# A row that marks continued runs: loaded broadcast from memory instead of compared per pair of tiles, with attribute columns written by GpSimd

### What does this kernel compute?

```python
edge_index = jnp.stack([src, dst])
x = _layernorm(x + _L0_gnn_ref(x, edge_attr_16, edge_attr_4, ...))   # messages, softmax over edges of a node, sum
x = _layernorm(x + _L1_gnn_ref(x, node_vec1, edge_attr_4, edge_attr_8, ...))
x = _layernorm(x + _L2_gnn_ref(x, node_vec1, edge_attr_16, edge_attr_4, ...))
x = _layernorm(x + _L3_gnn_ref(x, edge_index, edge_attr_4, edge_attr_16, ...))

# in each layer, with its own mid
out[n] = sum(mid[e] for e with dst[e] == n)      # segment_sum
```

### Which lines change?

The stage of the softmax (soften0) now also compares the row of destinations once, for all 200 tiles, and stores the result as a table IND of one row. In each of the four later stages `ind` is filled by a broadcast DMA from IND, issued by SyncE, and VectorE compares only `eq`. The attribute columns of the stored rows (sixteen small operations an iteration in update0, four copies in conv) are written by GpSimd ahead of its norm factors.

```diff
@@ soften0
+                sp.dma_start(before[:, :, :], tiles[:, :, 0:1], allow_slow_non_contiguous=True).then_inc(row_in, 16)
+                sp.dma_start(row[:, :, :], d["dst_row"][0:1, 1:E_pad + 1]
+                             .rearrange("o (t k e) -> (o t) k e", k=2, e=P)).then_inc(row_in, 16)
+                sp.wait_ge(same_done, 1)
+                sp.dma_start(d["IND"].rearrange("o (t k e) -> (o t) k e", k=2, e=P), same[:, :, :]).then_inc(stored, 16)
...
+                dve.wait_ge(row_in, 32)
+                dve.tensor_tensor(same[:, :, :], row[:, :, :], before[:, :, :].to_broadcast([NT // 2, 2, P]),
+                                  ALU.is_equal).then_inc(same_done, 1)
@@ class Runs
-        eng.tensor_tensor(self.eq[b][:, :, :], rows, dst_col.to_broadcast([P, PAIR, P]), ALU.is_equal)
-        eng.tensor_tensor(self.ind[b][:, :, :], rows, before_.to_broadcast([P, PAIR, P]),
-                          ALU.is_equal).then_inc(self.done[b], 1)
+    def load_carried(self, sp, d, at, b):
+        sp.dma_start(self.ind[b][:, :, :].rearrange("p k e -> p (k e)"), d["IND"][0:1, bass.ds(at, PAIR * P)]
+                     .partition_broadcast(P)).then_inc(self.carried[b], 16)
+    def same(self, eng, b, dst_col):
+        return eng.tensor_tensor(self.eq[b][:, :, :], self.rows(b), dst_col.to_broadcast([P, PAIR, P]), ALU.is_equal)
@@ update0, SyncE
+                def carries(i):
+                    for b in range(PLACES):
+                        free_apart(sp, g_done[b], i, passed)
+                        runs.load_carried(sp, d, pos(i, b), b)
                 def late(i):
                     for b in range(PLACES):
                         free(sp, x1_v[b], i)
+                        free_apart(sp, pre_done[b], i, passed)
...
                     messages(i)
+                    carries(i)
                     early(i + 1)
                     stores(i - 1)
                     late(i)
@@ update0, GpSimd (the same operations leave VectorE's update)
+                def attributes(i):
+                    n = i + 1
+                    for b in range(PLACES):
+                        free(pool, stored[b], 16 * i)
+                        apart(pool, x_in[b], 32 * n, passed)
+                        own = x0[b][:, :, C:C + 1]
+                        pool.tensor_tensor(ar[b][:, :, :], own, share[b][:, :, 4:5], ALU.mult).then_inc(ar_done[b], 1)
+                        pool.tensor_copy(x1[b][:, :, C:C + 1], own)
+                        pool.tensor_tensor(x1[b][:, :, C + 1:C + 2], own, own, ALU.mult)
+                        apart(pool, ar_done[b], n, passed)
+                        pool.tensor_tensor(x1[b][:, :, C + 2:C + 3], ar[b][:, :, :], ar[b][:, :, :],
+                                           ALU.mult).then_inc(x1_v[b], 1)
@@ update0, conv and conv3, VectorE
                         dve.wait_ge(seg_done[b], n)
+                        dve.wait_ge(runs.carried[b], 16 * n)
@@ conv, SyncE
                         runs.load(sp, d, at, b, in_[b])
+                        runs.load_carried(sp, d, at, b)
...
                         free(sp, xo_v[b], i)
+                        free_apart(sp, pre_done[b], i, passed)
@@ conv, GpSimd (the copy leaves VectorE's update)
+                def last(i):
+                    for b in range(PLACES):
+                        free(pool, stored[b], 16 * i)
+                        apart(pool, xd_in[b], 16 * i + 16, passed)
+                        pool.tensor_copy(xo[b][:, :, C:ROW], xd[b][:, :, C:ROW]).then_inc(xo_v[b], 1)
+                    norm.pool_factors(pool, i, xo_s, w["half"][:, :, 0:PAIR])
@@ conv3, VectorE
-                        free(dve, g_done[b], i)
+                        free(dve, seg_done[b], i)
```

More of the change, by code:

```diff
@@ L114, in staged_late, with free_apart @@
     tail(iters - 1)
+def free_apart(eng, sem, value, passed):
+    if not (isinstance(value, int) and value == 0):
+        apart(eng, sem, value, passed)
 def ready(eng, sems, i, b):
@@ L1855, in soften0 @@
         v, stored = A.sem("v"), A.sem("stored")
+        row, before, same = A.sb("row", [NT // 2, 2, P], I32), A.sb("before", [NT // 2, 2, 1], I32), A.sb("same", [NT // 2, 2, P])
+        row_in, same_done = A.sem("row_in"), A.sem("same_done")
+        assert NT % 2 == 0 and NT // 2 <= P
         with nc.Block() as block:
@@ L1865, in _ @@
                                      .rearrange("o (c e) -> (o c) e", e=CH)).then_inc(in_, 16)
+                tiles = d["dst_row"][0:1, 0:E_pad].rearrange("o (t k e) -> (o t) k e", k=2, e=P)
+                sp.dma_start(before[:, :, :], tiles[:, :, 0:1], allow_slow_non_contiguous=True).then_inc(row_in, 16)
[3 more added lines that the diff above has]
+                sp.dma_start(d["IND"].rearrange("o (t k e) -> (o t) k e", k=2, e=P), same[:, :, :]).then_inc(stored, 16)
                 sp.wait_ge(al_out, 2)
                 sp.dma_start(d["AL"], al[:, :, :, :].rearrange("p c k h -> p (c k h)")).then_inc(stored, 16)
-                sp.wait_ge(stored, 16)
+                sp.wait_ge(stored, 32)
             @block.vector
@@ L1971, in __init__, with rows @@
     def __init__(self, A):
-        self.row = A.sbs("row", [P, PAIR * P + 1], I32)
+        self.row = A.sbs("row", [P, PAIR * P], I32)
         self.eq, self.ind = A.sbs("eq", [P, PAIR, P]), A.sbs("ind", [P, PAIR, P])
-        self.done = A.sems("runs")
+        self.done, self.carried = A.sems("runs"), A.sems("carried")
     def load(self, sp, d, at, b, sem):
-        sp.dma_start(self.row[b][:, :], d["dst_row"][0:1, bass.ds(at, PAIR * P + 1)]
+        sp.dma_start(self.row[b][:, :], d["dst_row"][0:1, bass.ds(at + 1, PAIR * P)]
                      .partition_broadcast(P)).then_inc(sem, 16)
-    def matrices(self, eng, b, dst_col):
-        rows = self.row[b][:, 1:PAIR * P + 1].rearrange("p (k e) -> p k e", k=PAIR)
-        before_ = self.row[b][:, 0:PAIR * P].rearrange("p (k e) -> p k e", k=PAIR)[:, :, 0:1]
-        eng.tensor_tensor(self.eq[b][:, :, :], rows, dst_col.to_broadcast([P, PAIR, P]), ALU.is_equal)
-        eng.tensor_tensor(self.ind[b][:, :, :], rows, before_.to_broadcast([P, PAIR, P]),
-                          ALU.is_equal).then_inc(self.done[b], 1)
+    def load_carried(self, sp, d, at, b):
+        sp.dma_start(self.ind[b][:, :, :].rearrange("p k e -> p (k e)"), d["IND"][0:1, bass.ds(at, PAIR * P)]
+                     .partition_broadcast(P)).then_inc(self.carried[b], 16)
+    def rows(self, b):
+        return self.row[b][:, :].rearrange("p (k e) -> p k e", k=PAIR)
+    def same(self, eng, b, dst_col):
+        return eng.tensor_tensor(self.eq[b][:, :, :], self.rows(b), dst_col.to_broadcast([P, PAIR, P]), ALU.is_equal)
 class Norm:
@@ L2087, in _ @@
                 messages(0)
+                carries(0)
                 late(0)
@@ L2095, in _ @@
                 messages(iters - 1)
+                carries(iters - 1)
                 stores(iters - 2)
@@ L2103, in _ @@
             def _(pool):
-                norm.pool_factors(pool, 0, x1_s, w["half"][:, :, 0:PAIR])
+                def attributes(i):
[11 more added lines that the diff above has]
+                def last(i):
+                    attributes(i)
+                    norm.pool_factors(pool, i, x1_s, w["half"][:, :, 0:PAIR])
+                last(0)
                 with pool.Fori(1, iters) as i:
-                    norm.pool_factors(pool, i, x1_s, w["half"][:, :, 0:PAIR])
+                    last(i)
             @block.vector
@@ L2119, in sums @@
                         dve.wait_ge(in_[b], 32 * n)
-                        runs.matrices(dve, b, eint[b][:, :, 1:2])
+                        runs.same(dve, b, eint[b][:, :, 1:2]).then_inc(runs.done[b], 1)
                 def messages(i):
@@ L2167, in update @@
                     norm.vector(dve, i, pre, pre_done)
[L2168 to L2176, removed]
                 staged(dve, iters, sums, update, messages)
@@ L2323, in gathers, with last @@
                         source_rows(pool, d, l, b, xs, slot, row_in, top)
+                def last(i):
+                    for b in range(PLACES):
[3 more added lines that the diff above has]
+                    norm.pool_factors(pool, i, xo_s, w["half"][:, :, 0:PAIR])
                 gathers(0)
                 gathers(1)
-                norm.pool_factors(pool, 0, xo_s, w["half"][:, :, 0:PAIR])
+                last(0)
                 with pool.Fori(2, iters) as i:
                     gathers(i)
-                    norm.pool_factors(pool, i - 1, xo_s, w["half"][:, :, 0:PAIR])
-                norm.pool_factors(pool, iters - 1, xo_s, w["half"][:, :, 0:PAIR])
+                    last(i - 1)
+                last(iters - 1)
             @block.vector
@@ L2343, in matrices @@
                         dve.wait_ge(in_[b], 32 * n)
-                        runs.matrices(dve, b, meta[b][:, :, M_DST:M_DST + 1].bitcast(I32))
+                        runs.same(dve, b, meta[b][:, :, M_DST:M_DST + 1].bitcast(I32)).then_inc(runs.done[b], 1)
```

(4 more changed lines are left out.)

### What does the profiler show before the change?

One profiled execution on the slowest core, in us unless ns is written; L12 is line 12 of the kernel. 1 busy time (PEld: TensorE's weight loads), 2 busy tenths in 40 slices (PEclk: granted clock), 3 DMA queues, 4 the chain that ended last, 5 costly groups with the idle time before them and its releaser, 6 DMA issues. The chain is left out here.

```text
span 6439.1 us, 139710 instructions
## 1 busy us (share of the span) xinstructions
PE 5213.0 (81%) x35134; PEld 4704.5 (73%) x35134; DVE 4644.1 (72%) x18156; ACT 2992.4 (46%) x8911; POOL 3235.4 (50%) x4775
## 2 busy tenths in 40 slices
PE   1999999999978768888854548888868888778776
PEld 1888888888856547888844547777767777677776
DVE  1666666666645548999978978878868888777776
ACT  0666666666655556777731223333323323233333
POOL 0566666677543327777722333333323333267776
PEclk9999999999989989999977769999989999899998
DMA  1432222222258873333315653333323333233333
GB/s 51 74 74 77 80 82 75 75 80 82 74 102 149 153 154 77 79 80 81 79 47 136 150 134 77 78 78 83 78 62 84 80 81 82 62 80 89 86 87 68
DMA packets 1155365, 563.45 MB, mean 88 GB/s; under 512 B 504813, under 2 KB 1144636, under 8 KB 1155167
## 3 DMA queue, kind: packets, MB, share of 16 engines
q1 hardware_dynamic: 1052388, 487.85, 32.3%
q0 software_dynamic: 75680, 58.03, 5.2%
q10 hardware_dynamic: 27200, 16.49, 0.8%
HBM read 371.20 MB, written 235.84 MB: 94 GB/s over the span
## 5 line engine op out<-in xcount | busy, mean ns | idle before, releaser
L1028 PE MATMUL nodes_b_y<-cw_mid,nodes_tm 128*128 128x320 f32 x2352 | 829.7, 434 | 0.4
L941 ACT ACTIVATE nodes_tm<-nodes_b_t 128x384 f32<-128x384 f32 x1176 | 574.7, 489 | 513.5 <-PE nodes_b_t L1014 471.7
L2223 POOL DMA_INDIRECT l_xs<-D,l_slot x600 | 625.6, 1043 | 277.7 <-issue 229.6
L1029 PEld LDWEIGHTS nodes_b_y<-cw_head,nodes_tm 128*128 128x128 f32 x2352 | 447.5, 190 | 186.3 <-issue 0.8
L2022 POOL TENSOR_SCALAR l_n_ve<-l_n_mv 128x4 f32<-128x4 f32 x150 | 36.1, 241 | 1030.8 <-DVE l_n_mv L2013 1019.2
L901 DVE SCALAR_TENSOR_TENSOR nodes_u<-nodes_b_y,nodes_xin 128x160 f32<-128x160 f32 x784 | 265.5, 380 | 380.8 <-PE nodes_b_y L1030 380.8
L1029 PE MATMUL nodes_b_y<-cw_head,nodes_tm 128*128 128x160 f32 x2352 | 511.8, 299 | 0.0
L1030 PE MATMUL nodes_b_y<-cw_tail,nodes_tm 128*128 128x160 f32 x2352 | 511.7, 299 | 0.0
L2432 ACT ACTIVATE l_we<-l_bank 128x384 f32<-128x384 f32 x200 | 98.0, 490 | 815.4 <-PE l_bank L2492 815.4
L901 DVE SCALAR_TENSOR_TENSOR nodes_u<-nodes_b_y,nodes_xin,nodes_u 128x160 f32<-128x160 f32 x784 | 265.4, 380 | 222.7 <-PE nodes_b_y L1030 222.7
L912 DVE BATCH_NORM_STATS2 nodes_st<-nodes_u 128x6 f32<-128x160 f32 x1568 | 388.0, 310 | 0.0
(11 more groups left out here) (443 smaller groups left out, 17727.4 us busy)
## 6 DMA issues: line engine op xcount, KB each, us to landing
nodes_xin<-in_xa SPq DMA_DIRECT2D x392, 161.0 KB
out_x<-nodes_res SPq DMA_DIRECT2D x392, 160.0 KB, 1.8
l_xd<-D SPq DMA_DIRECT2D x300, 163.0 KB, 2.8
B<-sources_x SPq DMA_DIRECT2D x300, 160.0 KB, 5.1
l_xs<-B SPq DMA_DIRECT2D x300, 160.0 KB
l_row<-dst_row SPq DMA_DIRECT2D x300, 128.5 KB, 3.0
D<-l_xo SPq DMA_DIRECT2D x200, 163.0 KB
D<-upd_x SPq DMA_DIRECT2D x100, 163.0 KB, 3.7
```

The lines of the kernel that those rows point to most:

```text
L941: act.activation(tm[b][:, :], b_t[b % SLOTS][:, 0:3 * P], ACT.Copy).then_inc(turned_out[b], 1)
L1028: pe.matmul(b_y[s], tm[b][:, 2 * P:3 * P], mid[l][:, :], start=True, stop=False)
L1029: pe.matmul(b_y[s][:, 0:C], tm[b][:, 0:P], head[l][:, :], start=False, stop=False)
L2223: pool.indirect_dma_start(xs[b][:, k, :], None, d[f"D{l}"], bass.IndirectOffsetOnAxis(ap=slot[b][:, k:k + 1], axis=0), bounds_check=top, o ...
```

### How fast was the old version?

| what | before |
|---|---|
| median of three runs | 6454.52 us (6453.05 to 6456.02) |
| profiled execution | 6440.65 us, span 6439.1 us |
| busy share of the span | PE 81%, PEld 73%, DVE 72%, ACT 46%, POOL 50% |
| update0, 3500 to 3700 us | DVE 182.32 us of 200, PE 109.99, POOL 64.78, DMA share 0.64, 148 GB/s, PE clock 0.69 |
| conv, 4100 to 4300 us | DVE 161.87 us of 200, PE 168.62, POOL 70.21, DMA share 0.36, clock 1.00 |
| conv3, 6000 to 6440 us | DVE 313.72 us of 440, PE 330.10, POOL 304.70, DMA share 0.36, clock 0.92 |

### Did it help?

Slower: a run takes 2.5% more time than it did.

| | before | after |
|---|---|---|
| median | 6455.27 us (6453.05 to 6459.96, 4 runs) | 6619.34 us (6605.19 to 6621.86, 4 runs) |
| ratio | | 1.0249, 95% interval 1.0231 to 1.0266 |
| profiled execution | 6440.65 us | 6621.86 us |

A forecast was written before the change was run, and what follows sets the result against it. Stages have different limits: SyncE's issues would pace the update stage, while VectorE waits for TensorE in the middle convolutions. +35 (update) - 15 (copies) + 3 (row) = +23 us, giving 6478 us, range 6405 to 6512 us.

The forecast's parts named there:

- SyncE's issues will pace the update stage, +35 us: Update stage: four broadcasts bring SyncE to about 18.6 us an iteration against 17.2, times 25, +35 us; VectorE left at 14.6.
- In the middle convolutions the removed comparison gains nothing: Two middle convolutions: VectorE already waits 3.6 us an iteration for TensorE; removing the comparison only lengthens this wait, gaining nothing.
- SyncE has room there for four more issues: Two middle convolutions: SyncE's queue can take the four added broadcast issues; the sum holds no cost for them.
- The copies moved to GpSimd give back 15 us: Middle convolutions: attribute copies stand between norm and next messages, where TensorE waits for VectorE; 0.3 us an iteration, -15 us.
- Nothing in the last stage, 3 us in the softmax stage: Last stage: comparison stands ahead of a wait for TensorE, so no gain; computing and storing the row costs about 3 us once.
- The range: Whole kernel: 6405 to 6512 us around the predicted 6478 us.
- the strongest counter-case: Update stage: SyncE's issues have room, stage follows VectorE to about 15.7 us, giving back 36 us; kernel near 6405 us.

### Why was the prediction right about the side and wrong about the size?

The forecast was 6478 us (6405 to 6512), slower with a chance of 0.56; measured were 6619.34 us, 107 us over the upper end. Of the 181 us between the two traces, 114 came in the two middle convolutions, where the added broadcasts held up the rows that GpSimd gathers and TensorE waits for, and 44 in the update stage, where SyncE's queue was already full. Point by point:

- **"SyncE's issues will pace the update stage, +35 us": right, a little too small.** The forecast was 16.3 us for SyncE's 28 issues plus 2.3 for the four broadcasts, 18.6 us an iteration; it became 19.20, and the stage took 44 us more. With the broadcasts gone and the attributes still on GpSimd the period was 16.73 us, with SyncE waiting 0.2 us in 300: that is the mis-sized part of the sum. The broadcasts occupied the queue for 2.52 us. With the broadcasts there and the attributes back on VectorE the period was 19.19 us, without a wait of SyncE. What was missed is the second limit: with ScalarE issuing the broadcasts the median period was still 19.16 us.
- **"In the middle convolutions the removed comparison gains nothing": right.** In a like iteration VectorE waited longer for TensorE instead, 3.20 us for the first result where it was 0.62. Two kernels of which one compared both matrices there and the other one matrix, with its broadcasts out of the gathers' way, took 1712.2 and 1715.4 us for these stages.
- **"SyncE has room there for four more issues", and so the broadcasts cost nothing in the middle convolutions: this step failed, and it is the main cause.** SyncE had room. But the step counted issues and put at nothing what 128 KB each meet in the DMA engines. In these stages the broadcasts went out while GpSimd's last gathers did, the gathered rows landed 1.3 us later in the iteration (20.3 instead of 19.0 us after the first factor of the norm), TensorE's waits for them rose from 43.8 to 102.5 us, and after such a wait its granted clock fell (0.59 in one stretch, 1.00 ahead of it), which made one group of its matmuls 39 us longer. The two stages took 114 us more. On a second chip the same convolution code took 1817.3 us. With both matrices compared on VectorE in these stages alone they took 1712.2 us there, and with the same broadcasts issued 9.8 us behind the last gather 1715.4; with an eighth of the bytes, on yet another chip, 1727.5. The kernel came back from a ratio of 1.0249 to 1.0055 and 1.0061 in the first two of these. The ratio 1.0061 would be 6495 us on the first chip, inside the forecast range: the rest of the sum was sound. The trace of the kernel before held a warning: TensorE already waited for gathered rows, 43.8 us in 44 places, so that path had no slack.
- **"The copies moved to GpSimd give back 15 us": near without the broadcasts, not so with them.** Without broadcasts, the stages with the copies on GpSimd took 1712.2 us against 1734.7 before, some 22 us less, but on another chip, so the size is not shown. Its total was 34 us over that of the kernel before on its own chip, less than the losses elsewhere (its update stage took 463.0 us against 421 on the first chip), which fits a gain. With broadcasts, putting the copies back on VectorE made the stages 49 us shorter. There the rows landed 0.7 us sooner and TensorE reached them 0.4 us later; how much each did was not separated.
- **"Nothing in the last stage, 3 us in the softmax stage": right**, -1 and +4 us. The 3 us had no row under them.
- **The range** was built from the update stage alone and held no case in which the added traffic touches the convolutions; the strongest counter-case looked for was on the fast side. That case let the update stage follow VectorE at 15.7 us an iteration, where the sum itself had left VectorE 14.6. With SyncE pacing the stage neither was tried. That the kernel became slower at all does not rest on luck, as the update stage lost 44 us by the mechanism forecast; but most of the loss came from elsewhere.

One detail of the update stage was not seen either. GpSimd's last factor of the norm for the first two places takes 0.20 us before, and in the kernel after 1.32 (3663.05 to 3664.37), while VectorE multiplies `h` by `alpha`, twelve operations back to back from 3662.10 to 3664.32. The Trainium skill, "SBUF — State Buffer", section "SBUF: two separate sides", says that a VectorE operation with two SBUF inputs and a GpSimd operation that reads SBUF share one port pair, which whichever starts first holds for its whole instruction. The trace agrees that they exclude each other, and GpSimd was held up to the end of the whole row of multiplications, not of one; before the change the same wait fell on another of GpSimd's operations (2.23 us, from 3608.87 us). With the attributes back on VectorE it went back there (2.23 us, from 3645.90 us), and the period stayed at 19.19 us, so it cost nothing here.

### What carries over to other kernels?

Replacing a computation by a load is priced at three places: the issue on its queue (0.60 us on SyncE here, 19.20 us for 32, which matters where that queue is full), the engine relieved (which must be what its stage waits for), and the transfers in flight when the new one starts. List the waits that end with a DMA in every stage that gets the new load, even short ones, and put the load where nobody waits for a transfer: the same bytes issued behind the source loads cost 3 us instead of 105. An off-path saving may not be neutral either: with the broadcasts in place, the copies taken from VectorE left the stages 49 us longer, though no kernel here shows which of the shifts they caused did it.

### What did the hardware show that was not expected?

- TensorE's wait of 1.9 us for rows, with one of 0.6 us soon after, was followed by a granted clock of 0.59 in the next 4 us and cost another 1.4 us: 3.3 us in all for a wait of 1.9 us.
- The convolutions with the changed code took 1848.9 us in one profile and 1817.3 in another, on a chip on which the kernel before was only 0.4% faster. The group of matmuls that runs after the wait took 422.9 and 409.9 us in them, so part of the spread lies in this group.
- Thirty-two DMA issues on SyncE gave a period of 19.2 us within 0.1 us in all but the first and the last two iterations of the update stage, in five kernels; with 28 issues it was 16.73 to 16.90.
